# Attention products and MLP of a four-layer cross-attention kernel cut into smaller steps

## The edit

`a_attend` becomes four turns, one for each group of four heads, each waiting for the exponentials of its group. `c_attend` becomes two turns, each of four products. The MLP goes up in four turns into four tiles of 256 columns, and down in four turns into one tile. A tile that is filled over several turns counts as made at its first turn, in ring order, so that other tiles may be filled while it is open; its reader waits for a semaphore of its own (`s_pv0`, `s_pv1`, `s_down`). Every number of `TURNS` and `STARTS` is new. In the order of the first unit, ScalarE's `start` (wait for the second group of weights, and for all constants) now stands between `a_project(0)` and `a_project(1)`, where it stood behind both; on VectorE and GpSimd it stands ahead of `a_stack`, where it stood behind; SyncE's `a_load(1)` stands ahead of `a_gather(0)`.

```diff
 TURNS = [
-    ("a_project", (0,), dict(pe=2998, act=3679, dve=3737, pool=2603)),
-    ("a_project", (1,), dict(pe=4078, act=3844, pool=4318)),
-    ("a_stack", (), dict(dve=4973, pool=4321)),
-    ("start", (), dict(pe=4627, act=5330, dve=5371, pool=5263, sp=4737)),
-    ("a_gather", (), dict(sp=7256)),
+    ("a_project", (0,), dict(pe=7769, act=8011, dve=7851, pool=7734)),
+    ("start", (), dict(pe=9391, act=8427, dve=8690, pool=8774, sp=8658)),
+    ("a_project", (1,), dict(pe=8489, act=8600, pool=8489)),
+    ("a_stack", (), dict(dve=9446, pool=10388)),
+    ("b_residual", (), dict(pool=10972)),
+    ("a_gather", (), dict(sp=11718)),
...
-    ("a_weights", (7,), dict(pe=12044, act=11804)),
-    ("b_keys", (), dict(pe=12187, act=12183)),
-    ("a_attend", (), dict(pe=12437, act=12356)),
+    ("a_weights", (7,), dict(pe=16724, act=16547)),
+    ("a_attend", (0,), dict(pe=16565)),
+    ("a_attend", (1,), dict(pe=16854)),
+    ("a_attend", (2,), dict(pe=16874)),
+    ("a_attend", (3,), dict(pe=17109, act=17111)),
...
-    ("b_up", (0,), dict(pe=15380, act=15380)),
-    ("b_up", (1,), dict(pe=15428, act=15423)),
-    ("b_down", (0,), dict(pe=16069)),
-    ("b_down", (1,), dict(pe=16270)),
+    ("b_up", (0,), dict(pe=19578, act=19578)),
+    ("b_up", (1,), dict(pe=19746, act=19746)),
+    ("b_up", (2,), dict(pe=19820, act=19820)),
+    ("b_up", (3,), dict(pe=20234, act=19915)),
+    ("b_down", (0,), dict(pe=20264)),
+    ("b_down", (1,), dict(pe=20273)),
+    ("b_down", (2,), dict(pe=20533)),
+    ("b_down", (3,), dict(pe=20605)),
...
-    ("c_weights", (3,), dict(pe=25744, act=25744, dve=25713)),
-    ("c_weights", (4,), dict(pe=25748, act=25803, dve=25847)),
+    ("c_weights", (3,), dict(pe=30167, act=30146, dve=30167)),
+    ("c_weights", (4,), dict(pe=30183, act=30181, dve=30183)),
...
-    ("c_attend", (), dict(pe=27727, act=27727)),
+    ("c_attend", (0,), dict(pe=31969)),
+    ("c_attend", (1,), dict(pe=32117, act=32117)),
...
-            def a_attend(u):
-                wait_read(pe, "a", u, A_ST + 7)
-                wait_read(pe, "a", u, A_V)
-                wait_bank(pe, "a", u, A_PV)
-                for g in range(4):
-                    for s in range(2):
-                        for c in range(4):
...
+            def a_attend(u, g):
+                wait_read(pe, "a", u, A_ST + 4 + g)
+                if g == 0:
+                    wait_read(pe, "a", u, A_V)
+                    wait_bank(pe, "a", u, A_PV)
+                for s in range(2):
+                    for c in range(4):
...
+                if g == 0:
+                    mm.then_inc(made["a"], 1)
+                if g == 3:
+                    mm.then_inc(s_pv0, 1)
...
-                for m in range(4 * n, 4 * n + 4):
-                    mm = dense(tile("b", u, B_UP + n)[:, (m % 4) * P:(m % 4 + 1) * P], lambda t: w_up[:, t, m * P:(m + 1) * P], lambda t: n_t[:, t, :])
+                for m in range(2):
+                    mm = dense(tile("b", u, B_UP + n)[:, m * P:(m + 1) * P], lambda t: w_up[:, t, (2 * n + m) * P:(2 * n + m + 1) * P], lambda t: n_t[:, t, :])
...
             def b_down_(u, n):
                 if n == 0:
                     wait_bank(pe, "b", u, B_DOWN)
                 wait_read(pe, "b", u, B_UP + n)
-                for m in range(4 * n, 4 * n + 4):
+                for m in (2 * n, 2 * n + 1):
                     mm = pe.matmul(tile("b", u, B_DOWN)[:, 0:H], up[:, m, :], w_down[:, m, :], start=(m == 0), stop=(m == MT - 1))
-                if n == 1:
+                if n == 0:
                     mm.then_inc(made["b"], 1)
+                if n == 3:
+                    mm.then_inc(s_down, 1)
...
-            def c_attend(u):
-                wait_read(pe, "b", u, B_V)
-                pe.wait_ge(s_exp1, 8 * u + 8)
-                wait_bank(pe, "c", u, C_PV)
-                for half in range(2):
...
+            def c_attend(u, half):
+                pe.wait_ge(s_exp1, 8 * u + 4 * half + 4)
+                if half == 0:
+                    wait_read(pe, "b", u, B_V)
+                    wait_bank(pe, "c", u, C_PV)
```

More of the change, by code:

```diff
@@ L40 @@
 A_Q, A_K, A_V, A_S, A_M, A_ST, A_PV, A_OT, A_FT, A_OUT = 0, 1, 2, 3, 11, 12, 20, 21, 22, 23
-B_KV, B_NT, B_UP, B_DOWN, B_XT, B_Q, B_V = 0, 1, 2, 4, 5, 6, 7
+B_KV, B_NT, B_UP, B_DOWN, B_XT, B_Q, B_V = 0, 1, 2, 6, 7, 8, 9
 C_S, C_M, C_ST, C_PV, C_TR, C_FT, C_OUT = 0, 8, 9, 17, 18, 19, 20
-D_K, D_V, D_KK, D_VV, D_Q, D_S, D_PT, D_PV, D_XT, D_S3, D_PT3, D_OUT = 8, 9, 10, 11, 12, 13, 15, 16, 17, 18, 19, 20
+D_K, D_V, D_KK, D_VV, D_Q, D_S, D_PT, D_PV, D_XT, D_S3, D_PT3, D_OUT = 10, 11, 12, 13, 14, 15, 17, 18, 19, 20, 21, 22
 STARTS = (
-    0, 9960, 19904, 29903, 39877, 49832, 59768, 69793, 79769, 89746, 99692, 109676, 119663, 129646, 139641,
-    149568,
+    0, 10042, 20020, 30049, 40057, 50066, 60044, 70065, 80099, 90090, 100141, 110161, 120139, 130166, 140187,
+    150209,
 )
@@ L52 @@
     ("a_load", (), dict(sp=0)),
-    ("a_project", (0,), dict(pe=2998, act=3679, dve=3737, pool=2603)),
-    ("a_project", (1,), dict(pe=4078, act=3844, pool=4318)),
-    ("a_stack", (), dict(dve=4973, pool=4321)),
-    ("start", (), dict(pe=4627, act=5330, dve=5371, pool=5263, sp=4737)),
-    ("a_gather", (), dict(sp=7256)),
[L58 to L76, removed]
-    ("a_weights", (7,), dict(pe=12044, act=11804)),
-    ("b_keys", (), dict(pe=12187, act=12183)),
-    ("b_residual", (), dict(pool=12296)),
-    ("a_attend", (), dict(pe=12437, act=12356)),
-    ("b_load", (), dict(sp=12609)),
-    ("a_turn", (), dict(pe=12775, dve=12928)),
@@ L113 @@
-    ("c_weights", (4,), dict(pe=25748, act=25803, dve=25847)),
-    ("c_weights", (5,), dict(pe=26118, act=25930, dve=26244)),
-    ("c_weights", (6,), dict(pe=26298, act=26684, dve=26560)),
-    ("c_weights", (7,), dict(pe=26951, act=26951, dve=27408)),
-    ("c_attend", (), dict(pe=27727, act=27727)),
[L118 to L137, removed]
+    ("a_project", (0,), dict(pe=7769, act=8011, dve=7851, pool=7734)),
[3 more added lines that the diff above has]
+    ("b_residual", (), dict(pool=10972)),
@@ new lines @@
+    ("a_gather", (), dict(sp=11718)),
+    ("a_scores", (0,), dict(pe=12259, dve=12259)),
+    ("a_scores", (1,), dict(pe=12885, dve=12319)),
+    ("a_scores", (2,), dict(pe=12918, dve=12918)),
+    ("a_scores", (3,), dict(pe=12937, dve=12973)),
+    ("b_keys", (), dict(pe=13003, act=12979)),
+    ("a_scores", (4,), dict(pe=13157, dve=13030)),
+    ("a_scores", (5,), dict(pe=13234, dve=13335)),
+    ("a_scores", (6,), dict(pe=13739, dve=13739)),
+    ("a_scores", (7,), dict(pe=13792, dve=13975)),
@@ new lines @@
+    ("a_split", (), dict(dve=13987)),
+    ("a_maxima", (), dict(pe=14721, dve=14317, sp=14885)),
+    ("a_values", (), dict(pe=14959, dve=14959)),
+    ("a_residual", (), dict(pool=15014)),
+    ("a_weights", (0,), dict(pe=15613, act=15440)),
+    ("a_weights", (1,), dict(pe=15849, act=15849)),
+    ("a_weights", (2,), dict(pe=15858, act=15858)),
+    ("b_load", (), dict(sp=15888)),
+    ("a_weights", (3,), dict(pe=16083, act=16083)),
+    ("a_weights", (4,), dict(pe=16134, act=16134)),
+    ("a_weights", (5,), dict(pe=16201, act=16238)),
@@ new lines @@
+    ("a_weights", (6,), dict(pe=16326, act=16398)),
+    ("a_weights", (7,), dict(pe=16724, act=16547)),
[3 more added lines that the diff above has]
+    ("a_attend", (3,), dict(pe=17109, act=17111)),
+    ("a_turn", (), dict(pe=17706, dve=17706)),
+    ("a_join", (), dict(pe=17842, act=17842)),
+    ("a_out", (), dict(pe=18241, act=18241, dve=18253)),
+    ("a_norm", (), dict(dve=18654, pool=18292)),
+    ("b_keep", (), dict(pe=18353, dve=18825)),
@@ new lines @@
+    ("b_norm", (), dict(pe=18688, act=18688)),
+    ("fuse", (), dict(pe=19408, act=18976)),
+    ("b_up", (0,), dict(pe=19578, act=19578)),
+    ("b_up", (1,), dict(pe=19746, act=19746)),
+    ("b_up", (2,), dict(pe=19820, act=19820)),
+    ("b_up", (3,), dict(pe=20234, act=19915)),
+    ("b_split", (), dict(dve=20235, pool=20686)),
+    ("b_down", (0,), dict(pe=20264)),
+    ("b_down", (1,), dict(pe=20273)),
+    ("b_down", (2,), dict(pe=20533)),
+    ("b_down", (3,), dict(pe=20605)),
+    ("b_add", (), dict(dve=20755)),
@@ new lines @@
+    ("b_turn", (), dict(pe=21012, act=20808)),
+    ("b_project", (), dict(pe=21439, act=21439, pool=21426)),
+    ("b_stack", (), dict(dve=21977, pool=23365, sp=23900)),
+    ("c_scores", (0,), dict(pe=25418, dve=25720)),
+    ("c_scores", (1,), dict(pe=25745, dve=25745)),
+    ("c_scores", (2,), dict(pe=26050, dve=26054)),
+    ("c_scores", (3,), dict(pe=26149, dve=26115)),
+    ("c_scores", (4,), dict(pe=26445, dve=26411)),
+    ("c_scores", (5,), dict(pe=26701, dve=26595)),
+    ("c_scores", (6,), dict(pe=27066, dve=26967)),
@@ new lines @@
+    ("c_scores", (7,), dict(pe=27537, dve=27594)),
+    ("c_split", (), dict(dve=27824)),
+    ("c_maxima", (), dict(pe=28020, dve=28020, sp=27876)),
+    ("c_residual", (), dict(pool=27920)),
+    ("c_weights", (0,), dict(pe=29010, act=29008, dve=29097)),
```

(99 more changed lines are left out.)

## What the kernel has to compute

```python
# layer 0: 16 heads of 16; keys and values from [ctx, x]
attn = einsum('bkhd,bnhd->bhkn', q, kmat) / 16            # masked, softmax over 256
attn_out = einsum('bhkn,bnhd->bkhd', attn, v) @ out_w + out_b + residual
out = rmsnorm(attn_out)
out = gelu(out @ mlp_w1 + mlp_b1) @ mlp_w2 + mlp_b2 + residual    # 256 -> 1024 -> 256
# layer 1: 32 query heads of 8 on 8 key/value heads
attn = softmax(einsum('bkgld,bksd->bkgls', q, k) * scale + mask)
out = layernorm(einsum('bkgls,bksd->bkgld', attn, v) @ Wo + bo + hidden)
# layer 2: channel attention with ctx; layer 3: text attention with ctx; x + alpha * delta
```

## The kernel as it stood

| | |
|---|---|
| median of 3 runs | 730.95 us (730.93 to 731.47) |
| the profiled execution's own time | 729.43 us |
| its span | 727.6 us |
| TensorE products busy | 627.8 us (86%) |
| TensorE weight loads busy | 467.2 us (64%) |
| VectorE busy | 480.0 us (66%) |
| ScalarE busy | 395.5 us (54%) |
| GpSimd busy | 154.6 us (21%) |
| mean granted TensorE clock | 0.946 |
| chain that ended last, by engine | PE 43%, DVE 34%, issue 8%, ACT 7%, DMA 4%, POOL 2% |

### One profiled run, no edit

How to read it: one execution, slowest core, us unless ns; L and a number is a source line. 1 busy time by engine, 2 the same in 40 slices (tenths; PEclk the granted TensorE clock), 3 DMA queues, 4 the chain that set the end, 5 groups by cost and what they waited for, 6 DMA issues and landing times.

```text
span 727.6 us, 15301 instructions
## 1 busy us (share of the span) xinstructions
PE 627.8 (86%) x5200; PEld 467.2 (64%) x5200; DVE 480.0 (66%) x2185; ACT 395.5 (54%) x965; POOL 154.6 (21%) x213
## 2 busy tenths in 40 slices
PE   2497988999999999999998999999999989979586
PEld 2274756676676767677776767676776767657344
DVE  4313568586776767686867767676868677674653
ACT  2053463847464665748474646648484746556142
POOL 6012030312222221302222212213022222111000
PEclk8588899999999999999999999999999999999678
DMA  5906152433414161433335151524334341501100
GB/s 140 326 8 146 41 120 80 105 98 89 119 45 121 48 154 55 121 86 107 102 82 127 36 129 48 150 59 114 94 101 108 85 118 35 136 25 32 49 9 29
DMA packets 74077, 66.84 MB, mean 92 GB/s; under 512 B 38913, under 2 KB 65041, under 8 KB 71057
## 3 DMA queue, kind: packets, MB, share of 16 engines
q1 hardware_dynamic: 74000, 65.88, 34.9%
HBM read 49.14 MB, written 15.99 MB: 90 GB/s over the span
## 4 chain that ended last, share of the span: by engine, by line
PE 43%; DVE 34%; issue 8%; ACT 7%; DMA 4%; POOL 2%; SPq 0%; DVEq 0%; ACTq 0%; POOLq 0%
DVE m L952 10%; DVE masked L1015 8%; PE bank_b L588 8%; PE bank_a L464 8%; PE bank_b L464 7%; PE bank_c L644 4%; ACT L825 2%; DVE p L1033 2%; PE bank_a L543 2%; ACT up L825 2%; PE bank_c L634 2%; PE bank_c L620 2%; DVE m L1015 1%; POOL rs L1165 1%; DVE m L1080 1%
## 5 line engine op out<-in xcount | busy, mean ns | idle before, releaser
L1015 DVE CUSTOM_DVE_ANT_0 masked<-bank_c,m_l 128x128 f32<-128x128 f32 x512 | 112.7, 289 | 13.5 <-issue 13.5
L1033 DVE TENSOR_TENSOR p<-bank_c,m_s 128x512 f32<-128x512 f32 x128 | 86.3, 685 | 31.5 <-PE bank_c L634 30.8
L952 DVE TENSOR_REDUCE m<-bank_a 128x2 f32<-128x512 f32 x128 | 80.2, 681 | 17.7 <-PE bank_a L515 17.7
L797 ACT ACTIVATE p<-bank_a 128x512 f32<-128x512 f32 x128 | 65.5, 611 | 45.9 <-PE bank_a L532 45.6
L843 ACT ACTIVATE p<-p 128x512 f32<-128x512 f32 x128 | 75.7, 625 | 14.1 <-DVE p L1033 13.3
L588 PE MATMUL bank_b<-w_down,up 128*128 128x256 f32 x256 | 61.4, 383 | 3.0 <-ACT up L825 2.9
L515 PE MATMUL bank_a<-k0s,q0s 97*128 97x256 bf16 x256 | 43.3, 288 | 23.7 <-DMA k0s<-k0d 14.3
L464 PEld LDWEIGHTS bank_b<-n_t,w_up 128*128 128x128 f32 x512 | 61.1, 196 | 2.2 <-ACT n_t L818 1.1
L464 PE MATMUL bank_b<-n_t,w_up 128*128 128x128 f32 x512 | 62.4, 280 | 0.0
L620 PE MATMUL bank_c<-k1s,q1s 72*128 72x128 bf16 x512 | 50.1, 227 | 12.5 <-DVE m L1015 10.1
L588 PEld LDWEIGHTS bank_b<-w_down,up 128*128 128x128 f32 x256 | 47.3, 190 | 17.2 <-ACT up L825 8.8
(11 more groups left out here) (164 smaller groups left out, 1298.3 us busy)
## 6 DMA issues: line engine op xcount, KB each, us to landing
q1s<-q1d SPq DMA_DIRECT2D x48, 192.0 KB
k0d<-k0p SPq DMA_DIRECT2D x16, 384.0 KB, 2.8
k0s<-k0d SPq DMA_DIRECT2D x16, 384.0 KB, 4.3
h_t<-in_both_t SPq DMA_DIRECT2D x16, 256.0 KB, 2.7
k0s<-k0d SPq DMA_DIRECT2D x16, 256.0 KB, 5.1
q0d<-q0p SPq DMA_DIRECT2D x16, 192.0 KB, 2.3
q0s<-q0d SPq DMA_DIRECT2D x16, 192.0 KB, 2.8
q1d<-q1p SPq DMA_DIRECT2D x16, 192.0 KB, 2.3
```

Source lines behind the costliest of these rows:

```text
L797: act.activation(p0[:, s, 4 * g:4 * g + 4, :].rearrange("p h q -> p (h q)"), tile("a", u, k)[:, :], ACT.Exp, scale=1.0 / D0).then_inc(read ...
L952: dve.tensor_reduce(m0[:, 2 * n:2 * n + 2], tile("a", u, A_S + n)[:, :].rearrange("p (h n) -> p h n", h=2), AX_X, ALU.max, negate=True).th ...
L1015: ins = dve.tensor_tensor_reduce(masked[:, PLACE["c", u, C_S + n] % BANKS["c"], g, :], tile("c", u, C_S + n)[:, g * P:(g + 1) * P], m_l[:, ...
L1033: dve.tensor_tensor(p1[:, n * G1:(n + 1) * G1, :], tile("c", u, C_ST + n)[:, :].rearrange("p (g s) -> p g s", g=G1), m_s[:, u % SLOTS, :]. ...
```

## Timing with the edit

The kernel now needs 1.0% less time.

| | before | after |
|---|---|---|
| median | 730.94 us (4 runs) | 723.9 us (721.52 to 724.25, 4 runs) |
| ratio, 95% interval | | 0.9896 (0.9874 to 0.9918) |
| span of the profiled execution | 727.6 us | 721.9 us |
| mean granted TensorE clock | 0.946 | 0.953 |
| share of the chain: PE, DVE | 43%, 34% | 49%, 22% |

The kernel became about 7 us faster, clear of the noise. The work did not change: TensorE's products are busy for 625.7 us (627.8 before).

What follows compares the result with a forecast made beforehand. TensorE was taken to bound the long middle; terms -4 (GELU wait), -1 (finer pieces), +2.4 and -2 (start), -1 (drain) gave about -5.5 us, of which 4 was kept: 727 us, 80% range 717 to 736.

Steps and rivals of the forecast that it cites:

- TensorE bounds the middle, and the gain must come out of its idle time: Long middle: TensorE is busy 91.62 and 93.14 us in two 100 us stretches; gain must come from the idle 7 to 8.
- The cut of the MLP removes most of the wait for GELU, worth 4 us: MLP down products: of 0.64 us a unit waiting for GELU, 0.25 to 0.3 goes, about 4 us in 16 units.
- The wait of the second attention's scores stays; finer pieces between them win 1 us: Second attention's scores: the wait for VectorE's maxima, 9.4 us over nine units, stays; finer pieces between them win 1 us.
- The start loses 2.4 us and wins 2 back in the first value products: First unit: keys' copies wait for weights, first scores 2.4 us later; three quarters of attention products under exponentials return 2 us.
- The drain of the last unit gains 1 us: End of the kernel: the same cut of the attention products gains perhaps 1 us in the last unit.
- The way to the other side: Fourth up step behind two second-attention weight products: ScalarE idles, 0.3 us a unit, with start's loss 738 us; slower 0.33.

## Looking back

### Why the prediction was right in size and wrong in its main step

The main cause: the first attention's value products, one block of 1.95 us before, are cut into four pieces that TensorE runs between the score steps of the second attention, where it waits for VectorE's maxima. Two other products could then leave their old places for gaps which nothing had filled: the context keys' product went from those score steps to the first attention's scores, the context values' product of the third layer went from behind the up products to the turn of `x1`. The period is the mean time from one unit to the next in the middle, at a granted clock of 1.00; the last column is TensorE's wait for the second attention's maxima.

| kernel | time, us (kernel before beside it) | period, us | wait in seven units, us |
|---|---|---|---|
| before | 730.9 | 40.13 | 4.0 |
| whole change | 723.9 (730.9) | 39.71 | 3.3 |
| the two moves alone | 736.9 (731.4) | 40.2 | 7.1 |
| the two moves and this cut | 724.8 (729.8) | 39.72 | 3.1 |
| whole change but for this cut | 739.2 (729.8) | 40.24 | 1.9 in two units (change: 0.6) |

So with the moves in place the cut is worth 0.5 us a unit, and the change's 0.42 us a unit makes 4.6 us from unit 3 to unit 14. The kernels with and without the cut lie 10 to 16 us apart, each taken against the kernel before beside it; what goes beyond some 7 us of that (an estimate, 0.5 us in 14 steps) is not the period. With the two moves alone, 3.4 us were lost in the last step between units, at a granted clock of 0.85 for 0.96; without this one cut the granted clock fell in many units of the middle. The moves did not free the place beside GELU: that wait is 4.3 us in seven units with or without the cut, for 1.2 before. The cut spread out without the moves was not run. With the pieces side by side, in the kernel with all cuts and no move, the wait for the second attention's maxima stayed at the 4.0 us of before.

The points of the prediction:

- *TensorE bounds the middle, and the gain must come out of its idle time.* Right: over nine units its busy time is 334.0 us before and 335.0 after, while the nine units shrink from 361.2 to 357.4 us.
- *The cut of the MLP removes most of the wait for GELU, worth 4 us.* The reason given was that four GELU calls can run behind the last two up steps. This is the step that failed, by mechanism. TensorE's wait for GELU grew from 1.2 to 3.0 us in seven units. It moved from the down products to the fourth up step, whose bank is free only when GELU has read the first tile. With the MLP whole again and all else changed the kernel took 725.1 us at a period of 39.68 us, for 39.71 us: the cut brings nothing that can be told from noise. The prediction took the gain from the longest wait that the diff seemed to aim at, and did not ask in that sum what a ring of three banks does with a fourth tile.
- *The wait of the second attention's scores stays; finer pieces between them win 1 us.* About right in the net figure (4.0 to 3.3 us in seven units, an estimated 1.6 us in sixteen) and wrong about its meaning. With the new order and whole steps it is 8.0 us in seven units, with the value products in pieces it is 3.4. With the two moves alone it is 7.1, with the first attention's pieces added 3.1: these pieces are worth 0.57 us a unit there, and what shows in the change is the waits that the two moved products then closed (5.7 us in seven units), less those that opened.
- *The start loses 2.4 us and wins 2 back in the first value products.* The loss was 2.2 us at the first scores. The value products ended 1.0 us late, so 1.2 us came back there, not 2: one quarter of the products ran ahead of the last exponential, not three. The kernel was 1.2 us behind at unit 0's `x1` sum and level at unit 1's, in a step with a granted clock of 0.91 for 0.87.
- *The drain of the last unit gains 1 us.* Nothing came there: from the last `x1` sum to the end it is 63.3 us before and 63.4 after. The step from unit 14's to unit 15's sum, ahead of it, is 1.1 us shorter.
- *The way to the other side: the fourth up step stands behind two weight products, ScalarE idles before it, 0.3 us a unit.* A wait at that step is real, 0.43 us a unit, but it is TensorE that waits for ScalarE's GELU there. With the steps cut and put side by side in the old order the wait was 1.36 us a unit (in one of the seven units at the third step), and the kernel took 760.5 us. So the weight products in front of it rather seem to shorten it; that was not run by itself.

So 727 us came near by luck: the sum had about the right size (7 us measured for 4 forecast), but its largest term was a wait that in truth grew.

The granted clock takes part, beyond the period. The kernel with the change's order and all steps whole has a period only 0.1 us longer than before (40.25 for 40.13), 2 us in all, but took 740.2 us. Its TensorE waits over 0.4 us twice among the scores of one unit in the middle, at 522.98 and 525.54 us; then the clock falls. Columns: stretch, us, busy PE, PEld, DVE, ACT, POOL, granted clock, DMA share, GB/s.

```profile
520.00:526.00 6.00, 5.07 (x60) 4.13 (x59) 5.60 (x45) 4.15 (x10) 0.72 (x1) 0.96 0.25 69
526.00:532.00 6.00, 5.74 (x82) 4.32 (x81) 2.56 (x28) 1.19 (x2) 0.00 (x0) 0.50 0.01 3
```

From 526 to 532 us the granted clock is 0.50, the 1.2 GHz level, after six microseconds in which TensorE was busy for 5.07. The value products in that stretch took 3.64 us instead of 1.95, and that unit took 43.0 us instead of 40.2. From 528 to 532 us TensorE was busy all the time, and from 534 us on the clock is 1.00 again. The Trainium skill, TensorE: Matmul & The Clock Gate, Part 1, section "What's actually happening", says that the default state is throttled and activity releases it; the trace agrees in direction, since the clock fell after a stretch with idle time and came back after one without.

What makes it fall in one unit and not in the next is not shown: in seven other units of the same execution the same scores wait up to 0.6 us, with the two moves alone up to 0.8 us, and the clock of all those units is 1.00. In the change's trace it is 1.00 in every 100 us from 200 to 600 us, as in that of before. The two variants with the first attention's value products whole in the new order spread from 735 to 747 us, and their longer executions have the lower mean granted clock (0.943 at 735.6 us, 0.928 at 746.4 us). That the spread comes from such drops was read from these figures, not tested by itself.

### What to carry to other kernels

In a loop whose engine is busy 93% of the time, a product moved to fill one gap may already have been filling another. Count the waits over a whole period, not the one that a change aims at: moving two products alone turned 5.7 us of waits into 6.2 us of others. Here the cut of a block paid where its pieces were put between the steps of a neighbour that another engine paces; the second attention's value products, whose two pieces stand side by side in TensorE's order, brought nothing that can be seen. One more tile than the ring has banks brought a wait of its own.

### What the runs showed of the hardware

TensorE's granted clock can fall to half in the middle of a stretch in which it is busy for 5 of 6 us, after waits below 0.5 us each; one such drop lasted some 7 us and cost about 3 us (a unit of 43.0 us instead of 40.2). Waits as long in other units brought no drop. Switching ScalarE from the exponential to GELU cost 1.3 us from the end of one call to the start of the next (345.23 to 346.55 us), with nothing to be seen beside the load's 1.28 us.
